# Row transposes of a later tile moved ahead of the second product in two expert stages

**Profiler page.** One profiled execution on the slowest core, in us unless ns is written; L12 is line 12 of the kernel. 1 busy time (PEld: TensorE's weight loads), 2 busy tenths in 40 slices (PEclk: granted clock), 3 DMA queues, 4 the chain that ended last, 5 costly groups with the idle time before them and its releaser, 6 DMA issues.

```text
span 642.5 us, 10719 instructions
## 1 busy us (share of the span) xinstructions
PE 519.7 (81%) x3402; PEld 352.5 (55%) x3402; DVE 361.0 (56%) x1058; ACT 228.2 (36%) x460; POOL 303.9 (47%) x302
## 2 busy tenths in 40 slices
PE   3899999999997998934999999999840338929992
PEld 1567677666665645402777767777520323516772
DVE  6897879887985587101444444444178746113435
ACT  3376758666772221100232323333211232102330
POOL 2230151263155047777777777777300002768750
PEclk9999999999997798975999999999885558968997
DMA  8300202200000710001788988887260000725935
GB/s 293 119 35 2 68 1 82 94 3 1 3 3 0 224 45 2 2 2 41 232 275 257 237 257 262 268 268 229 90 269 1 0 0 1 246 69 180 307 141 197
DMA packets 40735, 77.14 MB, mean 120 GB/s; under 512 B 8786, under 2 KB 16666, under 8 KB 40560
## 3 DMA queue, kind: packets, MB, share of 16 engines
q1 hardware_dynamic: 31664, 63.82, 30.9%
q0 software_dynamic: 9024, 12.72, 6.5%
HBM read 69.79 MB, written 14.57 MB: 131 GB/s over the span
## 4 chain that ended last, share of the span: by engine, by line
PE 65%; DVE 11%; POOL 8%; DMA 7%; issue 5%; ACT 3%; SPq 0%; POOLq 0%; DVEq 0%; ACTq 0%
PE bank L1693 15%; PE bank L1711 10%; PE bank L1513 9%; POOL table L524 7%; PE bank L1499 6%; PE bank L1528 5%; PE bank L1666 4%; PE bank L1701 3%; PE bank L1683 3%; PE bank L1414 2%; PE bank L1422 2%; DMA stage<-in_w 2%; DVE stage L1112 2%; PE bank L1620 1%; DVE st L1120 1%
## 5 line engine op out<-in xcount | busy, mean ns | idle before, releaser
L1693 PE MATMUL bank<-stage 128*128 128x352 f32 x312 | 111.1, 480 | 1.7 <-DMA stage<-in_w 0.9
L535 POOL DMA_INDIRECT token_y<-stage,table_sb x78 | 79.8, 1024 | 31.8 <-issue 18.0
L529 POOL DMA_INDIRECT stage<-rows_x,table_sb x78 | 79.3, 1017 | 27.9 <-issue 18.9
L770 DVE CUSTOM_DVE_ANT_0 stage<-bank,stage 128x512 f32<-128x512 f32 x128 | 80.7, 687 | 15.2 <-PE bank L1499 12.3
L1225 ACT ACTIVATE stage<-bank 128x512 f32<-128x512 f32 x128 | 69.5, 598 | 47.5 <-PE bank L1513 47.5
L1711 PE MATMUL bank<-stage,e_hT 88*128 88x256 f32 x312 | 81.6, 383 | 1.0 <-DVE e_hT L1055 1.0
L1048 DVE TENSOR_TENSOR e_h<-e_act,bank 128x176 f32<-128x176 f32 x78 | 26.3, 337 | 87.3 <-ACT e_act L1307 87.3
L1513 PEld LDWEIGHTS bank<-ident,stage 128*128 128x128 f32 x512 | 55.2, 141 | 35.2 <-issue 32.8
L1513 PE MATMUL bank<-ident,stage 128*128 128x128 f32 x512 | 69.9, 278 | 3.1 <-ACT stage L1225 2.7
L1307 ACT ACTIVATE e_act<-bank 128x176 f32<-128x176 f32 x78 | 24.7, 317 | 134.1 <-PE bank L1693 134.1
L1711 PEld LDWEIGHTS bank<-stage,e_hT 88*128 88x128 f32 x312 | 59.9, 192 | 22.7 <-DVE e_hT L1055 1.5
(11 more groups left out here) (220 smaller groups left out, 714.0 us busy)
## 6 DMA issues: line engine op xcount, KB each, us to landing
stage<-in_w SPq DMA_DIRECT2D x30, 704.0 KB
stage<-in_w SPq DMA_DIRECT2D x48, 352.0 KB
stage<-token_y SPq DMA_DIRECT2D x4, 1024.0 KB, 8.0
stage<-in_w SPq DMA_DIRECT2D x18, 176.0 KB
stage<-in_ctxT SPq DMA_DIRECT2D x4, 512.0 KB, 4.3
stage<-in_mask SPq DMA_DIRECT2D x4, 512.0 KB, 8.0
stage<-token_y SPq DMA_DIRECT2D x4, 512.0 KB, 5.5
rows_x<-xn SPq DMA_DIRECT2D x6, 256.0 KB, 9.8
```

Of the source, the lines that this page charges most:

```text
L529: gp.indirect_dma_start(out=xg[:, u, :], out_offset=None, in_=xn_dram[y.n][:, :], in_offset=bass.IndirectOffsetOnAxis(column[:, 0:1], 0), ...
L535: gp.indirect_dma_start(out=y_dram[y.n][:, :], out_offset=bass.IndirectOffsetOnAxis(column[:, 1:2], 0), in_=e_y[:, u, :], in_offset=None, ...
L770: V.tensor_tensor_reduce(out=z_sb[:, s % 2, j, :], in0=bank[j][:], in1=mask[:, b % 2, k // 4, :], scale=-1.0, scalar=BIG, op0=ALU.add, op1 ...
L1693: last = M.matmul(bank[2 + u % 2][:, 0:2 * I_EXP], xgT[:, u, c, :], w13[:, u, c, :], start=(c == 0), stop=(c == CC - 1))
```

**Starting point.**

| | us |
| --- | --- |
| time, median of 3 runs (lowest to highest) | 643.73 (642.61 to 644.67) |
| the profiled execution's own time | 644.25 |
| its span in the profile | 642.5 |
| TensorE busy (matmuls) | 519.7, 81% |
| VectorE busy | 361.0, 56% |
| ScalarE busy | 228.2, 36% |
| GpSimd busy | 303.9, 47% |
| chain that ended last | PE 65%, DVE 11%, POOL 8%, DMA 7% |
| of it by line | `up` L1693 15%, `down` L1711 10%, `turn_h` L1701 3%, `turn` L1683 3% |

**Computes.**

```python
# first layer: x is (1024, 256), w13[e] (352, 256), w2[e] (256, 176)
def step(acc, ews):
    w13_e, w2_e, cw_e = ews
    gu_e = x @ w13_e.T
    h = jax.nn.silu(gu_e[:, :I]) * gu_e[:, I:]
    return (acc + cw_e[:, None] * (h @ w2_e.T), None)
# second layer: W1, W3 (8, 256, 176), W2 (8, 176, 256)
h1 = jnp.einsum('td,edh->eth', X, W1)
h3 = jnp.einsum('td,edh->eth', X, W3)
y = jnp.einsum('eth,ehd->etd', jax.nn.silu(h1) * h3, W2)
out = jnp.einsum('etd,te->td', y, gate_full)
```

**Change tried.** In `one` of TensorE, which issues the work of one step of the pipeline, `turn` of tile t+3 is now issued before `down` of tile t and no longer after it. In `one` of VectorE, `take_x` of tile t+3 is now issued before `gated` of tile t+1. Both serve both layers. Waits, buffers, shapes and the other engines' orders are as they were. The order of TensorE per step goes from up, down, turn, turn_h to up, turn, down, turn_h, and that of VectorE from gated, take_x, take_h to take_x, gated, take_h.

```diff
--- before.py
+++ after.py
@@ -1055,10 +1055,10 @@
                     V.tensor_copy(e_hT[:, q].rearrange("p c n -> p (c n)"), bank[4 + q][0:IC, 0:2 * P]).then_inc(f["hT_ev"], 1)
 
                 def one(t, u, more, turn, first, first_x=False):
+                    if turn:
+                        take_x(t + 3, (u + 3) % NB, first_x)
                     if more:
                         gated(t + 1, (u + 1) % 2, first)
-                    if turn:
-                        take_x(t + 3, (u + 3) % NB, first_x)
                     if more:
                         take_h(t + 1, (u + 1) % 2, first)
 
@@ -1720,9 +1720,9 @@
                 def one(t, u, rnd, more, turns, first):
                     if more:
                         up(t + 1, (u + 1) % NB, rnd + (u + 1) // NB, first and t + 1 < 2)
-                    down(t, u, rnd, first and t < 2)
                     if turns:
                         turn(t + 3, (u + 3) % NB, rnd + (u + 3) // NB, False)
+                    down(t, u, rnd, first and t < 2)
                     if more:
                         turn_h(t + 1, (u + 1) % NB, first and t + 1 < 2)
```

**Forecast.** It took TensorE's order to bound the kernel where the change acts, with 0.11 us of slack for the gating product. 643.7 + 7.2 - 1 gave about 650 us; it predicted 650.3 us, range 646.5 to 656.

**Outcome.** Run time went up by 1.5%.

The changed kernel takes 652.94 us (median of 4 runs, 652.43 to 654.92) against 643.66 us (642.61 to 644.67): 9.3 us more. The ratio is 1.015, with a 95% interval of 1.0123 to 1.0177, so the change costs time beyond the noise. The profiled execution took 653.03 us, with a span of 651.3 us.

What follows compares the result with a forecast made beforehand.

Steps and rivals of the forecast that it cites:

- main term: Both expert layers: gating product late behind VectorE's copy, 0.10 us more per tile, 72 tiles, 7.2 us.
- its last: First layer: a slower pace gives back perhaps 1 us of some 4 us lost in scattered short stops.
- The cause of the slower time: Tile step: gating product ends at S+1.10, past S+1.00 where it costs nothing; first product starts S+1.41, before S+1.31.
- The copy's start, 0.42 us after the transposes, and the next VectorE operation 0.34 us behind: VectorE after the change: these two delays make the gating product run from S+0.76 to S+1.10.
- The dearer case of the forecast: VectorE: operations don't overlap, gating waits for the whole 0.42 us copy; 0.18 us per tile, 656 us; no separate chance.
- 72 tiles at 0.10 us, 7.2 us: Tiles with a row transpose beside them, 57 in the first layer, 15 in the second: 0.10 us more each.
- One microsecond given back by the slower pace: First layer: of some 4 us of short stops on weights and rows, a slower pace returns perhaps 1 us.
- The other side, no change at about 643 us: Gating still in time through transposes seen earlier, or all old stops removed; chance 0.06 within 0.3%.

**Why the prediction was right in its main term and wrong in its last.**

- **The cause of the slower time, forecast and shown.** In a tile's step TensorE waits for VectorE's gating product. With the copy of the row transposes ahead of it, the gating starts 0.76 us after the first product's last issue in place of 0.55, and ends at 1.09 in place of 0.89. TensorE has work for only about 1.00 us until it needs the result. A tile so takes 2.59 to 2.60 us in place of 2.49, in 57 tiles of the first layer and 15 of the second. With VectorE's order put back and TensorE's new order kept, the gap was 2.49 us again and the time 646.36 us, where the kernel before took 644.15 on that chip. With only half of the copy ahead of the gating, which then ends 0.95 us after the issue, it was 2.49 us and 643.09 us.
- **The copy's start, 0.42 us after the transposes, and the next VectorE operation 0.34 us behind: right in a usual tile.** Both are in the timeline after to 0.01 us (360.30, 360.72, 361.06). The copy's record is 0.42 us long, so the next operation starts 0.08 us before it ends. The Trainium skill, "Perfetto Trace Analysis", section "DVE / Act Engine Instruction", says that a record runs to the acknowledged write, while the next instruction may begin to read once the one before has executed. The trace agrees: 0.34 us apart against records of 0.42, and 0.20 apart against records of 0.29 for half the columns. The dearer case of the forecast, where the gating waits for the whole 0.42 us and the time is 656 us, came about in 1 of 72 tiles, where the two starts are 0.43 us apart.
- **72 tiles at 0.10 us, 7.2 us: right.** The two expert stages grew by 6.27 and 1.64 us in the profiled executions, 7.9 in sum; 0.5 us of that is the term below.
- **One microsecond given back by the slower pace: wrong, the step that failed.** The forecast read some 4 us of short stops in the first layer as waits on weights and rows that a slower pace would shorten. Before, 7 x 0.31 = 2.2 us of them were the turn of the loop of six tiles, and only about 2 us were irregular (the two largest 1.7 us in sum, one of them a wait of 0.86 us for weights). The irregular ones did all but vanish, more than the 1 us forecast. But each of the 7 turns now costs about 0.6 us, 2.1 us more in sum, and another 0.4 us goes at the entry and the exit of the loop. The stop on TensorE is about 0.38 us in place of 0.31, and in the two tiles after it VectorE's copy starts 0.51 us after the transposes in place of 0.42. Before, VectorE's gating product came 0.09 us late there as well, but within its slack of 0.11 us: it was taken back (gaps of 2.58 and then 2.40 us in place of 2.49). Now it stands on the path, and nothing is taken back (2.69 and then 2.60). With the loops on TensorE and VectorE written out all those stops vanished, and the 56 middle gaps fell from 149.87 to 144.68 us. The term should have been about +0.5 us in the first layer: 149.87 - 56 x 2.59 = 4.8 us of stops, before 143.75 - 56 x 2.49 = 4.3.
- **What makes up a turn of the loop stays open.** The Trainium skill, "Advanced Engine Details and Errata", section "Control Flow Timing", states some 108 ns for a compare and branch. The stop here is three times that before the change (0.31 us), and no run here splits it into parts; nor was TensorE's loop written out without VectorE's.
- **The sum.** The forecast was 650.3 us, 6.6 us more; its terms give 7.2 - 1 = 6.2, and for the other 0.4 it names none. The measured difference is 9.3. With +0.5 in place of -1 the terms give 7.7, close to the 7.9 us by which the two stages grew. The rest is outside the expert stages: 0.9 us in the profiled pair, and the medians differ by another 0.5 us from the spans. Single runs of the unchanged kernel spread over 8 us on the other chip, so that rest is not put down to a cause.
- **The other side, no change at about 643 us: it needed the transposes to be seen sooner than 0.42 us after their start, or all old stops to go.** Neither happened.

**What to carry to other kernels.**

When an in-order engine serves two streams of work, compare what each ready operation holds up. A copy that is needed a whole tile later must not stand ahead of the product that the busiest engine waits for next, even if it is ready first; here 0.34 us on VectorE against 0.11 us of slack cost 0.10 us at each of 72 tiles. Count the slack from the timeline of one tile before moving an operation, and if it must go first, a part of it that fits the slack costs nothing in a usual tile (half of the copy: 2.49 us per tile, 643.09 us in all).

Look at the period of the stops, not only at their sum. Stops that come back every sixth tile in a loop of six belong to the loop, and they grow when an engine without slack has to take them too.

**What the runs showed of the hardware that was not expected.**

- The turn of a hardware loop costs 0.31 us per six tiles where only TensorE is on the path, and about 0.6 us where VectorE is as well; in the second of these the copy starts 0.09 us late at two tiles in a row. With half of the copy ahead of the gating, where the slack is 0.04 us, it is 0.5 us. With the loops written out it is nothing.
- GpSimd sets a second limit just above TensorE's: a gather of 1.02 us and a hand-out of 1.04 us, each with 0.30 us between, are 2.66 us per tile, so TensorE's 2.49 us pace lives on the rows gathered ahead. With TensorE's new order alone ScalarE waited 6.4 us for hand-outs and the weight loads 12.1 us for gathered rows (306 to 456 us); in the changed kernel, at 2.59 us per tile, there were no such waits, and none in the kernel before either.
- The clock at the start of the first layer's tiles differs between executions. The granted clock was 0.50 (1.2 GHz) from 303 to 306 us before and 1.00 (2.4 GHz) in the same stretch with TensorE's new order alone; its first two gaps were 2.39 and 2.49 us in place of 3.79 and 3.48, 2.4 us gained. From 290 to 300 us TensorE was busy 3.67 us before and 1.35 us in that run, at 0.50 in both. The code up to that stage is the same, but each kernel was profiled once, so whether the clock goes with the order or changes from run to run is open. A comparison of two single profiles can be off by 2.4 us for it.
